# Group norm on transposed 32-blocks by VectorE instead of TensorE, in an fp32-exact adaLN block

## The chip, the cores and the metric

The kernel runs on one NeuronCore of one Trainium2 chip. The metric is device time in microseconds (us) from the first to the last instruction of one execution, with what lies around it. Before the change the median of three runs is 2861.83 us (2860.11 to 2861.95). The engines are TensorE (PE; PEld is its weight load), VectorE (DVE), ScalarE (ACT), GpSimd (POOL) and SyncE (SP, which issues the DMAs).

## The reference, cut to what matters

```python
# x: (2, 4096, 512); two halves, attention-like and feed-forward
h = layernorm(x) * (1 + ca) + sa
xx = prev(h) - h                                   # the token before, minus this one
lin = lambda mix, W: (h + xx * mix) @ W.T          # six projections, 512 x 512 each
r = sigmoid(lin(x_r, W_r));  decay = exp(-softplus(lin(x_w, W_w)))
k = tanh(lin(x_k, W_k));     v = lin(x_v, W_v)
alpha = sigmoid(lin(x_a, W_a));  g = sigmoid(lin(x_g, W_g))
state_t = state_{t-1} * decay_t + (alpha * k * v)_t    # scan along the tokens
m = (r * state).reshape(tokens, 16 heads, 32)
mn = (m - mean32(m)) / sqrt(var32(m) + GN_EPS)         # group norm, groups of 32 features
x = x + ga * ((mn * gn_w + gn_b) * g @ W_out.T + b_out)
x = x + gb * ffn(layernorm(x) * (1 + cb) + sb)         # 512 -> 2048 -> 512, relu
```

## The kernel before, in words

Two stages run one after the other: `attention` (16 blocks of 512 tokens) and `feed_forward` (16 blocks). The change is in `attention` alone. Everything there lies with features on the 128 partitions and 512 tokens along the free dimension, in four chunks `c` of 128 features.

A block runs six phases, one for each projection, in the order w, k, a, v, r, g. Each phase has four **pieces** (one for each 128 input features), so a block has 24, numbered `n` = 0 to 23. A piece is 12 matmuls of 128x512: every fp32 product is three matmuls on a high and a low half (`split_product`, lines 61 to 63). The pieces are made by three engines: ACT scales the token before (`scale_prev`, L622), DVE adds the token itself (`mix_piece`, L868), ACT rounds to the high half (`hi_piece`, L630), DVE takes the rest as the low half (`lo_piece`, L873). `HI_RING = 4` lets the makers be four pieces ahead of PE. The results of a phase leave PSUM through ACT (`out_of_psum`, L660) or, for v, DVE (`use_v`, L891). Six PSUM banks hold them in turn, so the third output of a phase waits until the first output of the phase before has left.

The rest of a block's DVE work is a chain: `use_a`, `use_v`, `scan` (L899), `use_r` (L910), then the group norm. Before the change the group norm goes through PE: `split_rs` (L917, L919) splits the product into halves, `center_chunk` (L492, L493) subtracts the mean by a matmul with a 128x128 matrix, ACT copies it out and squares it (L690, L699), `variance` (L501) sums the squares by matmuls with a 128x4 matrix, `group_root` makes the inverse root on DVE by 12 small instructions, ACT spreads it over 32 columns (`wide`, L704), PE turns it by 16 transposes (`widen`, L511), `normalise` (L934) multiplies. It begins at the end of block i and ends in phase k of block i+1. Then come `gate_y` (L941), `y_hi_chunk`, `y_lo_chunk` and the output product `output(i)`, 48 matmuls that stand between phases v and r of block i+1. `copy_output` (L717) and a DMA store it. The next block's layer norm is done by DVE (L849, L859) and turned by 16 PE transposes (`transpose_x`, L479) in phase r.

Each engine runs its own list in the order in which the code is written, and waits on semaphores. The order is set by hand in a `body` function for each engine; blocks 1 to 14 are a loop. After the last block a tail finishes the group norm, the output product and the first layer norm of the feed-forward stage, one after the other.

Of the kernel before, what the change touches and what calls it, by code (L numbers as in the profile page):

```python
# [22 lines left out]
I32 = mybir.dt.int32  # L23
ACT = mybir.ActivationFunctionType

P = 128
# [6 lines left out]
GPC = P // GROUP  # L33
# [13 lines left out]
GATE_RING = 2  # L47
# [18 lines left out]
def moments_steps(dve, step, steps_before, stats, mean, var_eps, scratch):  # L66
# [9 lines left out]
    dve.tensor_scalar(mean, mean, 0.5, None, ALU.mult).then_inc(step, 1)  # L76
# [5 lines left out]


def inverse_root(dve, step, steps_before, value, root, bits, scratch):

    count = [steps_before]

    def then(instruction):  # L90

        instruction.then_inc(step, 1)
        count[0] += 1
        dve.wait_ge(step, count[0])

    then(dve.tensor_scalar(bits, value.bitcast(I32), 1, None, ALU.logical_shift_right))
    then(dve.tensor_scalar(bits, bits, -1.0, float(0x5F3759DF), ALU.mult, ALU.add))
    for _ in range(NEWTON):
        then(dve.tensor_tensor(scratch, root, root, ALU.mult))
        then(dve.scalar_tensor_tensor(scratch, scratch, -0.5, value, ALU.mult, ALU.mult))  # L100
        then(dve.scalar_tensor_tensor(root, scratch, 1.5, root, ALU.add, ALU.mult))


NEWTON = 3
ROOT_STEPS = 2 + 3 * NEWTON

# [74 lines left out]
def attention(nc, x, o_out, gate_dram, mixes, w_proj, w_out, b_out, gn, cT_in, wmod, w1_view, silu,  # L181
              modulation, hT, w1_raw, identity, centering, group_mean, keep_in, batches, seq):
# [12 lines left out]
    with ExitStack() as ctx:  # L195
# [13 lines left out]
        center_in = sb("center_in", [P, P])  # L209
        center = sb("center", [P, P], F32R)  # L210
# [9 lines left out]
        square = sb("square_wide", [P, 2, TOK])  # L220
        wmod_y = under(nc, "wmod_y", [P, 2, KC, D])

        y_hi = sb("y_hi", [P, KC, TOK], F32R)
        y_lo = sb("y_lo", [P, KC, TOK], F32R)
# [6 lines left out]
        g_mean = sb("g_mean", [P, GPC])  # L231
# [6 lines left out]
        half = sb("half", [P, SUB])  # L238
        state = sb("state", [P, KC])
        stats = sb("stats", [P, SUB, 6])  # L240
        mean = sb("mean", [P, SUB])
# [3 lines left out]
        g_var = sb("g_var", [P, SUB * HEADS])  # L245
        g_rstd = sb("g_rstd", [P, SUB * HEADS])
        g_scratch = sb("g_scratch", [P, SUB * HEADS])
        squares = wides = [square[:, 0], square[:, 1], o_stage[:, 0], o_stage[:, 1]]
# [45 lines left out]
        rs_hi_set = sem("rs_hi_set")  # L294
        rs_lo_set = sem("rs_lo_set")
        center_done = sem("center_done")
        centered = sem("centered")
        squared = sem("squared")
        var_done = sem("var_done")
        g_var_set = sem("g_var_set")  # L300
        root_step = sem("root_step")
        wide_set = sem("wide_set")
        wide_done = sem("wide_done")
        normed = sem("normed")
# [9 lines left out]

        def center_bank(c):
            return aux(0) if c == 0 else aux(1)
# [19 lines left out]
        mod_rows_sb = square[0:batches]  # L336
# [8 lines left out]
        def _(sp):  # L345
# [17 lines left out]
            def body(i):  # L363
                load_x(i + 1)
                for s in range(SUB):
# [5 lines left out]
            loads = [(ident, identity), (center_in, centering), (g_mean, group_mean),  # L371
                     (mix, mixes), (gn_wb, gn), (keep, keep_in)]
# [26 lines left out]
            load_x(blocks, 0)  # L399
            for s in range(SUB):  # L400
                store_o(blocks - 2, s)
            sp.wait_ge(gates_out, 48)
            sp.wait_ge(scanned, KC * blocks)
            for s in range(2):
                sp.wait_ge(o_stored[s], 16 * 2)
            sp.dma_start(decay[:], o_view[0:SUB].rearrange("s p d -> p s d")).then_inc(first_in, 16)
            sp.wait_ge(lo_ready, PIECES * blocks)
            for q in range(2):
                sp.dma_start(mixed_in[:, q], gate_dram[q][:, 0:D].partition_broadcast(P))\
                  .then_inc(first_in, 16)  # L410
# [9 lines left out]
        def _(pe):  # L420
# [42 lines left out]
            def transpose_x(b, c):  # L463
# [4 lines left out]
                if c >= 2:  # L468
                    pe.wait_ge(h_ready, KC * b + c - 1)
                elif isinstance(b, int) and b == 1:  # L470
                    if c == 0:
                        pe.wait_ge(gate_step, GATE_STEPS + 1)
                    else:
                        pe.wait_ge(mod_set, 2)
                elif not isinstance(b, int) or b > 1:
                    pe.wait_ge(out_copied, SUB * (b - 2 if not isinstance(b, int) or b < blocks
                                                  else b - 1) + c + 3)
# [5 lines left out]
            def center_chunk(i, c, after=True):  # L483
                pe.wait_ge(rs_lo_set, KC * i + c + 1)

                if c >= 2:
                    pe.wait_ge(centered, KC * i + c)
                elif after:
                    pe.wait_ge(h_ready, KC * (i + 1) + 4 - c)
                else:  # L490
                    pe.wait_ge(out_copied, SUB * (i - 1) + 4 - c)
                pe.matmul(center_bank(c), center[:], y_hi[:, c, :], start=True, stop=False)  # L492
                pe.matmul(center_bank(c), center[:], y_lo[:, c, :], start=False, stop=True)\  # L493
                  .then_inc(center_done, 1)

            def variance(i, c):

                pe.wait_ge(squared, KC * i + c + 1)
                for s in range(SUB):
                    at = s * HEADS + c * GPC  # L500
                    last = pe.matmul(aux(0)[:, at:at + GPC], squares[c][:, s * P:(s + 1) * P],  # L501
                                     g_mean[:], start=True, stop=True)
                last.then_inc(var_done, 1)

            def widen(j, c):

                pe.wait_ge(wide_set, KC * j + c + 1)
                if c >= 2:
                    pe.wait_ge(normed, KC * j + c - 1)
                for s in range(SUB):  # L510
                    last = pe.transpose(aux(c + 1)[:, s * P:(s + 1) * P],  # L511
                                        wides[c][:, s * P:(s + 1) * P], ident[:])
                last.then_inc(wide_done, 1)

            def output(j):

                pe.wait_ge(w_ready[NP], 1)
                for s in range(SUB):
                    if s < 2:
                        pe.wait_ge(normed, KC * j + s + 3)  # L520
                    else:
                        pe.wait_ge(out_copied, SUB * j + s - 1)
# [9 lines left out]
            def body(i, before, after):  # L532
                first = not before
                project(i, 0, 0)
                if before:
                    variance(i - 1, 1)
                    center_chunk(i - 1, 3)
                project(i, 0, 1)
                if before:
                    variance(i - 1, 2)  # L540
                project(i, 0, 2)
                if before:
                    variance(i - 1, 3)
                project(i, 0, 3)
                project(i, 1, 0)
                project(i, 1, 1)
                if before:
                    widen(i - 1, 0)
                    widen(i - 1, 1)
                project(i, 1, 2)  # L550
                if before:
                    widen(i - 1, 2)
                    widen(i - 1, 3)
# [1022 lines left out]
```

## Time and profile before

| | before |
|---|---|
| median of three runs | 2861.83 us |
| the profiled execution: its time | 2862.65 us |
| its span, first to last instruction | 2860.7 us |
| attention, one block of the loop | 86.02 us, 16 blocks |
| feed-forward stage | from 1449.06 us to the end |
| busy share of the whole span: PE, DVE, ACT, POOL | 98%, 61%, 39%, 16% |
| granted TensorE clock, mean of the span | 0.991 |

A matmul's time in the profile is the time until its result is out, and matmuls overlap, so what a matmul costs PE is read from the distance between two starts. The same holds in a smaller way for DVE and ACT: an instruction begins a little before the one ahead of it has ended, so its cost in a row of work is the distance of the starts.

### The profile page before, as it was taken

The page shows a single profiled execution, that of the slowest core. Times are in us where ns is not written, and L with a number is a line of the kernel's source. Part 1 is how long each engine was busy: PE and PEld are TensorE (multiplying, and loading weights), DVE is VectorE, ACT ScalarE, POOL GpSimd, SP SyncE. Part 2 cuts the span into 40 slices and gives each one's busy share as a digit, 9 for nine tenths or more (in the row PEclk, how much of TensorE's full clock was granted, in tenths as well). Part 3 has the DMA queues.
Part 4 walks back from the last instruction along what each step waited for, and adds up shares of the span by engine and source line. Part 5 has one row for each costly group of instructions (what it writes and reads, how often), then busy time and mean ns, then how long its engine had stood idle before and what let it go on. Part 6 is the DMA issues. An engine that isn't in the chain of part 4 may idle for free.

```text
span 2860.7 us, 37303 instructions
## 1 busy us (share of the span) xinstructions
PE 2810.0 (98%) x12752; PEld 2312.4 (81%) x12752; DVE 1752.7 (61%) x2977; ACT 1109.0 (39%) x1827; POOL 446.3 (16%) x308
## 2 busy tenths in 40 slices
PE   7999999999999999999889999999999999999998
PEld 4688888888888888888778888888888888888887
DVE  7777877787877787877765545544445444445441
ACT  5565666665666565666422111111111111111111
POOL 2100000000000000000033222222222222222221
PEclk9999999999999999999889999999999999999999
DMA  6000000000000000000241122121221111221210
GB/s 223 15 30 16 25 18 29 29 29 15 23 21 29 29 29 15 22 22 30 96 158 43 32 59 56 46 59 16 58 59 48 55 45 28 59 59 44 59 30 15
DMA packets 182401, 126.73 MB, mean 44 GB/s; under 512 B 130136, under 2 KB 130392, under 8 KB 181856
## 3 DMA queue, kind: packets, MB, share of 16 engines
q1 hardware_dynamic: 182368, 126.30, 14.6%
q8 instruction: 19, 0.31, 0.0%
q14 instruction: 14, 0.11, 0.0%
HBM read 76.98 MB, written 33.57 MB: 39 GB/s over the span
## 4 chain that ended last, share of the span: by engine, by line
PE 49%; DVE 1%; issue 0%
PE f_ps L61 16%; PE f_ps L62 16%; PE f_ps L63 16%; DVE h_lo L1423 0%; DVE xn L1440 0%; DVE x2t L1444 0%; DVE xn L1435 0%; DVE w_hi L1477 0%; DVE h_hi L1421 0%
## 5 line engine op out<-in xcount | busy, mean ns | idle before, releaser
L61 PE MATMUL ps<-in_hi,w_hi 128*128 128x512 f32 x1536 | 611.3, 398 | 12.7 <-DVE in_lo L873 4.9
L63 PE MATMUL ps<-in_hi,w_lo 128*128 128x512 f32 x1536 | 600.1, 391 | 0.0
L62 PE MATMUL ps<-in_lo,w_hi 128*128 128x512 f32 x1536 | 599.8, 391 | 0.0
L1352 ACT ACTIVATE hid<-f_ps,b 128x512 f32<-128x512 f32 x256 | 176.3, 689 | 1059.4 <-PE f_ps L63 1059.4
L1430 DVE CAST hid_hi<-hid 128x512 fp32r<-128x512 f32 x256 | 109.7, 428 | 709.9 <-PE f_ps L63 611.4
L1493 POOL TENSOR_TENSOR hid_lo<-hid,hid_hi 128x512 fp32r<-128x512 f32 x256 | 381.1, 1489 | 964.4 <-DVE hid_hi L1430 964.4
L873 DVE TENSOR_TENSOR in_lo<-mixed_in,in_hi 128x512 fp32r<-128x512 f32 x384 | 279.0, 727 | 281.3 <-ACT in_hi L630 281.2
L61 PE MATMUL f_ps<-h_hi,w_hi 128*128 128x512 f32 x1024 | 400.6, 391 | 5.7 <-DVE h_lo L1423 5.7
L62 PE MATMUL f_ps<-h_lo,w_hi 128*128 128x512 f32 x1024 | 400.0, 391 | 0.0
L63 PE MATMUL f_ps<-h_hi,w_lo 128*128 128x512 f32 x1024 | 399.9, 391 | 0.0
L61 PE MATMUL f_ps<-w_hi,hid_hi 128*128 128x512 f32 x1024 | 398.3, 389 | 0.0
L62 PE MATMUL f_ps<-w_lo,hid_hi 128*128 128x512 f32 x1024 | 398.3, 389 | 0.0
L63 PE MATMUL f_ps<-w_hi,hid_lo 128*128 128x512 f32 x1024 | 398.3, 389 | 0.0
L630 ACT ACTIVATE in_hi<-mixed_in 128x512 fp32r<-128x512 f32 x384 | 242.5, 632 | 308.0 <-PE ps L63 282.1
L61 PEld LDWEIGHTS ps<-in_hi,w_hi 128*128 128x128 f32 x1536 | 289.3, 188 | 80.9 <-ACT u L660 10.9
L63 PEld LDWEIGHTS ps<-in_hi,w_lo 128*128 128x128 f32 x1536 | 289.0, 188 | 62.6
L62 PEld LDWEIGHTS ps<-in_lo,w_hi 128*128 128x128 f32 x1536 | 289.6, 189 | 57.5
L868 DVE SCALAR_TENSOR_TENSOR mixed_in<-hT,unmix,mixed_in 128x512 f32<-128x512 f32 x384 | 288.0, 750 | 17.5 <-ACT mixed_in L622 15.6
L622 ACT ACTIVATE mixed_in<-hT,mix 128x512 f32<-128x512 f32 x384 | 273.1, 716 | 10.1 <-DVE in_lo L873 10.0
L61 PEld LDWEIGHTS f_ps<-h_hi,w_hi 128*128 128x128 f32 x1024 | 193.2, 189 | 48.0 <-DVE h_lo L1423 4.2
L63 PEld LDWEIGHTS f_ps<-h_hi,w_lo 128*128 128x128 f32 x1024 | 193.4, 189 | 40.5
L1082 POOL TENSOR_TENSOR rstd<-var_eps,half 128x4 f32<-128x4 f32 x17 | 19.2, 1132 | 1325.0 <-DVE var_eps L78 1325.0
(119 smaller groups left out, 3323.9 us busy)
## 6 DMA issues: line engine op xcount, KB each, us to landing
xt<-in_x SPq DMA_DIRECT2D x17, 1024.0 KB, 5.3
o<-o_stage SPq DMA_DIRECT2D x64, 256.0 KB, 2.0
x2t<-in_x SPq DMA_DIRECT2D x16, 1024.0 KB, 5.3
xn<-o SPq DMA_DIRECT2D x16, 1024.0 KB, 6.2
xn<-hT SPq DMA_DIRECT2D x240, 64.0 KB, 2.3
out<-x2t SPq DMA_DIRECT2D x15, 1024.0 KB, 8.1
wmod_y<-in_wmod SPq DMA_DIRECT2D x4, 1024.0 KB, 10.0
w_raw<-in_W SPq DMA_DIRECT2D x1, 4096.0 KB, 14.0
```

Of the source, the lines that this page charges most:

```text
L61: pe.matmul(acc, a_hi, b_hi, start=first, stop=False)
L62: pe.matmul(acc, a_hi, b_lo, start=False, stop=False)
L63: return pe.matmul(acc, a_lo, b_hi, start=False, stop=last)
L622: act.activation(mixed_in[:, n % F32_RING], hT[:, c, 0:TOK], ACT.Copy, scale=mix[:, n:n + 1]).then_inc(prev_scaled, 1)
L630: act.activation(in_hi[:, n % HI_RING], mixed_in[:, n % F32_RING], ACT.Copy)\
L868: dve.scalar_tensor_tensor(made, hT[:, c, 1:1 + TOK], unmix[:, n:n + 1], made, ALU.mult, ALU.add).then_inc(mix_ready, 1)
L873: dve.tensor_tensor(in_lo[:, n % HI_RING], mixed_in[:, n % F32_RING], in_hi[:, n % HI_RING].bitcast(F32), ALU.subtract)\
L1082: pool.tensor_tensor(rstd[:], var_eps[:], half[:], ALU.pow)\
L1352: act.activation(hid[:, j % 2], up_bank[j % 2], ACT.Relu, bias=b1[:, j:j + 1])\
L1430: dve.tensor_copy(hid_hi[:, j % 2], hid[:, j % 2]).then_inc(hid_hi_set, 1)
L1493: pool.tensor_tensor(hid_lo[:, j % 2], hid[:, j % 2], hid_hi[:, j % 2].bitcast(F32), ALU.subtract).then_inc(hid_lo_set, 1)
```

## The change

Group norm no longer uses PE. DVE turns the product in blocks of 32x32 (`turn`, a DVE transpose), so that the 32 features of a group lie along the free dimension; a block of 512 columns then holds 16 runs of 32. DVE sums the runs (`group_sum`), subtracts the mean (`group_center`), ACT squares (`group_square`), DVE sums again (`group_variance`), GpSimd makes the inverse root with three small instructions for each chunk (`group_rstd`), DVE multiplies (`group_scale`) and turns back (`turn_back`), ACT applies `gn_w` and `gn_b` (`group_affine`).

The output product moves from between phases v and r to between r and g. The transposes of the next block move from phase r to phase g. The layer norm of blocks 1 to 15 moves from DVE to ACT. `GATE_RING` goes from 2 to 4 slots, so that the sigmoids of a and r no longer wait for a slot inside a phase. In the tail the feed-forward's first layer norm and transposes go ahead of the last output product.

```diff
-GATE_RING = 2
+GATE_RING = 4
@@ PE: body(i, before, after)
-                project(i, 0, 0)
-                if before:
-                    variance(i - 1, 1)
-                    center_chunk(i - 1, 3)
...
+                for m in range(2):
+                    for k in range(KC):
+                        project(i, m, k)
...
+                for m in (3, 4):
+                    for k in range(KC):
+                        project(i, m, k)
                 if before:
                     output(i - 1)
...
+                project(i, 5, 0)
                 if after:
                     transpose_x(i + 1, 0)
                     transpose_x(i + 1, 1)
+                project(i, 5, 1)
                 if after:
                     transpose_x(i + 1, 2)
                     transpose_x(i + 1, 3)
-                project(i, 5, 0)
-                project(i, 5, 1)
-                center_chunk(i, 0, after)
                 project(i, 5, 2)
-                center_chunk(i, 1, after)
                 project(i, 5, 3)
-                variance(i, 0)
-                center_chunk(i, 2)
@@ DVE: the new steps
+            def turn(i, c):
+                dve.wait_ge(gate_used, 2 * KC * i + KC + c + 1)
+                dve.transpose(turned[:, c, :], u[:, c, :]).then_inc(blocks_turned, 1)
+            def group_sum(i, c):
+                dve.wait_ge(blocks_turned, KC * i + c + 1)
+                dve.tensor_reduce(g_sum[:, c, :], runs(turned, c), AXIS.X, ALU.add)\
+                   .then_inc(summed, 1)
+            def group_center(i, c):
+                dve.wait_ge(summed, KC * i + c + 1)
+                dve.scalar_tensor_tensor(runs(turned, c), wide(g_sum, c), -1.0 / GROUP,
+                                         runs(turned, c), ALU.mult, ALU.add).then_inc(centered, 1)
+            def group_variance(i, c):
+                dve.wait_ge(squared, KC * i + c + 1)
+                dve.tensor_reduce(g_sum[:, c, :], runs(square, c), AXIS.X, ALU.add)\
+                   .then_inc(var_summed, 1)
+            def group_scale(j, c):
+                dve.wait_ge(g_rstd_set, KC * j + c + 1)
+                dve.tensor_tensor(runs(turned, c), runs(turned, c), wide(g_rstd, c), ALU.mult)\
+                   .then_inc(scaled, 1)
+            def turn_back(j, c):
+                dve.wait_ge(scaled, KC * j + c + 1)
+                dve.transpose(normed[:, c, :], turned[:, c, :]).then_inc(turned_back, 1)
@@ ACT
+            def layer_norm(b, s):
+                act.wait_ge(ln_rstd, 2 * (b + 1))
+                act.activation(xt[:, s, :], xt[:, s, :], ACT.Identity,
+                               bias=negated[:, s:s + 1], scale=rstd[:, s:s + 1])\
+                   .then_inc(xn_ready, 1)
@@ GpSimd
+            def group_rstd(j, c):
+                pool.wait_ge(var_summed, KC * j + c + 1)
+                pool.tensor_tensor(g_var[:, c, :], g_sum[:, c, :], share[:], ALU.mult)\
...
+                pool.tensor_tensor(g_var[:, c, :], g_var[:, c, :], g_eps[:], ALU.add)\
...
+                pool.tensor_tensor(g_rstd[:, c, :], g_var[:, c, :], half[:], ALU.pow)\
@@ the tail, PE
-            center_chunk(last, 3)
-            for c in range(1, KC):
-                variance(last, c)
-            for c in range(KC):
-                widen(last, c)
-            output(last)
             for c in range(KC):
                 transpose_x(blocks, c)
+            output(last)
```

Three places where the change moves instructions. On PE, the seam between two blocks of the loop: the end of phase g, the loop's branch, and the first matmuls of what follows. Before (L501 is `variance`, L492 and L493 are `center_chunk`):

```order
L61 MATMUL ps<-in_hi,w_hi 128x512
L62 MATMUL ps<-in_lo,w_hi 128x512
L63 MATMUL ps<-in_hi,w_lo 128x512
L501 MATMUL ps<-g_mean,square_wide 128x4 x4
L492 MATMUL ps<-y_hi,center 128x512
L493 MATMUL ps<-y_lo,center 128x512
L599 REGISTER_ALU
L599 COMPARE_AND_BRANCH
```

The same place after:

```order
L61 MATMUL ps<-in_hi,w_hi 128x512
L62 MATMUL ps<-in_lo,w_hi 128x512
L63 MATMUL ps<-in_hi,w_lo 128x512
L514 REGISTER_ALU
L514 COMPARE_AND_BRANCH
```

The group norm's matmuls are gone from between the pieces.

On DVE, the end of block 0 (the loop's body has the same order): after the four `use_r`. Before (L910 `use_r`, L917 and L919 `split_rs`, L868 and L873 the next block's pieces):

```order
L910 TENSOR_TENSOR u<-u,gates 128x512
L868 SCALAR_TENSOR_TENSOR mixed_in<-hT,unmix,mixed_in 128x512
L917 CAST y_hi<-u 128x512
L919 TENSOR_TENSOR y_lo<-u,y_hi 128x512
L910 TENSOR_TENSOR u<-u,gates 128x512
L868 SCALAR_TENSOR_TENSOR mixed_in<-hT,unmix,mixed_in 128x512
L873 TENSOR_TENSOR in_lo<-mixed_in,in_hi 128x512
L917 CAST y_hi<-u 128x512
L919 TENSOR_TENSOR y_lo<-u,y_hi 128x512
```

After (L813 `turn`, L823 `group_sum`, L829 `group_center`, L834 `group_variance`, L765 and L770 the pieces):

```order
L807 TENSOR_TENSOR u<-u,gates 128x512
L813 STREAM_TRANSPOSE turned<-u 128x512
L823 TENSOR_REDUCE g_sum<-turned 128x16
L765 SCALAR_TENSOR_TENSOR mixed_in<-hT,unmix,mixed_in 128x512
L829 SCALAR_TENSOR_TENSOR turned<-g_sum,turned 128x512
L823 TENSOR_REDUCE g_sum<-turned 128x16
L765 SCALAR_TENSOR_TENSOR mixed_in<-hT,unmix,mixed_in 128x512
L770 TENSOR_TENSOR in_lo<-mixed_in,in_hi 128x512
L829 SCALAR_TENSOR_TENSOR turned<-g_sum,turned 128x512
L834 TENSOR_REDUCE g_sum<-square_normed 128x16
L765 SCALAR_TENSOR_TENSOR mixed_in<-hT,unmix,mixed_in 128x512
L770 TENSOR_TENSOR in_lo<-mixed_in,in_hi 128x512
```

The next block's first pieces now alternate with the group norm's sums instead of with the split.

On ACT, the end of block 0, up to the sigmoids of phase g, which free the PSUM banks that the next block's phase w needs. Before (L684 `modulated`, L622 `scale_prev`, L630 `hi_piece`, L690 and L699 `center_out` and `center_square`, L660 `out_of_psum`):

```order
L684 ACTIVATE hT<-ps,current 128x512 x2
L622 ACTIVATE mixed_in<-hT,mix 128x512 x2
L630 ACTIVATE in_hi<-mixed_in 128x512
L622 ACTIVATE mixed_in<-hT,mix 128x512
L690 ACTIVATE u<-ps 128x512
L699 ACTIVATE square_wide<-u 128x512
L630 ACTIVATE in_hi<-mixed_in 128x512
L622 ACTIVATE mixed_in<-hT,mix 128x512
L690 ACTIVATE u<-ps 128x512
L699 ACTIVATE square_wide<-u 128x512
L660 ACTIVATE g_sig<-ps 128x512 x2
```

After (L594 `modulated`, L532 `scale_prev`, L540 `hi_piece`, L607 `group_square`, L570 `out_of_psum`):

```order
L607 ACTIVATE square_normed<-turned 128x512
L540 ACTIVATE in_hi<-mixed_in 128x512
L594 ACTIVATE hT<-ps,current 128x512 x2
L532 ACTIVATE mixed_in<-hT,mix 128x512
L607 ACTIVATE square_normed<-turned 128x512
L540 ACTIVATE in_hi<-mixed_in 128x512
L532 ACTIVATE mixed_in<-hT,mix 128x512
L540 ACTIVATE in_hi<-mixed_in 128x512
L532 ACTIVATE mixed_in<-hT,mix 128x512
L570 ACTIVATE g_sig<-ps 128x512 x2
```

The sigmoids now stand behind the third `hi_piece` of the next block, not behind the second.

## Rows read from the trace of the kernel before

**Rows 1.** The page's head: span of the profiled execution.

```profile
span 2860.7 us, 37303 instructions
```

**Rows 2.** Busy time and count of each engine in one block of the loop.

```profile
620.76:706.78 86.02, 85.72 (x409) 71.37 (x408) 65.13 (x116) 53.65 (x93) 1.01 (x1) 1.00 0.07 24
```

**Rows 3.** Timeline of PE (start, duration): two pieces apart, and around transposes.

```profile
701.34 0.39 PE L61 MATMUL ps<-in_hi,w_hi 128*128 128x512 f32 x1
...
704.06 0.39 PE L61 MATMUL ps<-in_hi,w_hi 128*128 128x512 f32 x1
...
706.78 1.04 PE L479 MATMUL ps<-ident,xt 128*128 128x128 f32 x8
...
707.89 0.39 PE L62 MATMUL ps<-in_lo,w_hi 128*128 128x512 f32 x1
```

**Rows 4.** Instructions by line in that block: one of three matmuls of a product.

```profile
L61 PE MATMUL ps<-in_hi,w_hi 128*128 128x512 f32 x96 | 38.1, 397 | 0.3 <-ACT u L660 0.3
...
L61 PE MATMUL ps<-w_hi,y_hi 128*128 128x512 f32 x16 | 6.2, 389 | 0.0
```

**Rows 5.** Who waited for whom in that block: total, times, longest.

```profile
DVE in_lo L873 <- ACT in_hi L630: 17.7, 12, 2.8
ACT in_hi L630 <- PE ps L63: 17.2, 11, 2.4
...
PE ps L61 <- ACT u L660: 0.3, 1, 0.3
```

**Rows 6.** Windows of DVE work: a split, `group_root`, `normalise` with `gate_y`; then layer norm.

```profile
633.68:634.75 1.07, 1.07 (x6) 0.91 (x5) 1.04 (x4) 0.87 (x2) 0.00 (x0) 1.00 0.00 0
653.19:656.34 3.15, 3.15 (x16) 2.56 (x15) 2.64 (x13) 1.94 (x4) 0.00 (x0) 1.00 0.00 0
662.32:663.87 1.55, 1.55 (x9) 1.24 (x8) 1.42 (x4) 0.00 (x0) 0.00 (x0) 1.00 0.00 0
691.93 1.91 DVE L859 TENSOR_SCALAR xt<-xt,mean,rstd 128x512 f32<-128x512 f32 x4
```

**Rows 7.** DVE instructions nearest to the added ones: statistics, a 32x32 transpose, the scan.

```profile
675.49 0.69 DVE L849 BATCH_NORM_STATS2 stats<-xt 128x6 f32<-128x512 f32 x1
676.09 0.73 DVE L868 SCALAR_TENSOR_TENSOR mixed_in<-hT,unmix,mixed_in 128x512 f32<-128x512 f32 x1
...
1516.30 2.48 DVE L1413 STREAM_TRANSPOSE hT<-xn 128x512 f32<-128x512 f32 x4
...
L899 DVE TENSOR_TENSOR_SCAN u<-decay,state,u 128x512 f32<-128x512 f32 x64 | 82.2, 1284 | 2.3
```

**Rows 8.** POOL instructions, and DVE instructions that ran beside them.

```profile
682.64 1.01 POOL L1082 TENSOR_TENSOR rstd<-var_eps,half 128x4 f32<-128x4 f32 x1 [85.02 <-DVE var_eps L78]
682.83 0.69 DVE L885 TENSOR_TENSOR u<-u,gates 128x512 f32<-128x512 f32 x1
...
45.76 4.61 POOL L124 TENSOR_TENSOR w_lo<-w_raw,w_hi 128x2048 fp32r<-128x2048 f32 x1 [13.33 <-ACT w_hi L118]
46.23 4.69 DVE L873 TENSOR_TENSOR in_lo<-mixed_in,in_hi 128x512 fp32r<-128x512 f32 x1 [0.35 <-ACT in_hi L630]
L1493 POOL TENSOR_TENSOR hid_lo<-hid,hid_hi 128x512 fp32r<-128x512 f32 x256 | 381.1, 1489 | 964.4 <-DVE hid_hi L1430 964.4
```

**Rows 9.** Timeline of ACT: sigmoids, a high half, a scale.

```profile
638.57 1.07 ACT L660 ACTIVATE g_sig<-ps 128x512 f32<-128x512 f32 x2
639.53 0.63 ACT L630 ACTIVATE in_hi<-mixed_in 128x512 fp32r<-128x512 f32 x1
640.05 0.72 ACT L622 ACTIVATE mixed_in<-hT,mix 128x512 f32<-128x512 f32 x1
```

**Rows 10.** A block's first matmul; the tail's last copy; the next stage's first DMA.

```profile
641.17 0.40 PE L61 MATMUL ps<-in_hi,w_hi 128*128 128x512 f32 x1
...
1445.00 0.60 ACT L717 ACTIVATE o_stage<-ps 128x512 f32<-128x512 f32 x1 [2.12 <-PE ps L63]
1449.06 0.34 SPq L1228 DMA_DIRECT2D b<-in_b  x1
```

More of the change, by code:

```diff
@@ L81 @@
 MOMENT_STEPS = 6
[L84 to L105, printed above, removed]
 def under(nc, name, shape):
@@ L481, in transpose_x @@
                 last.then_inc(t_done, 1)
[L483 to L513, printed above, removed]
             def output(j):
@@ L518, in output @@
                 for s in range(SUB):
[L519 to L520 removed]
+                    if s < 2 and not (isinstance(j, int) and j == blocks - 1):
+                        pe.wait_ge(h_ready, KC * (j + 1) + s + 3)
+                    elif s < 2:
+                        pe.wait_ge(h_ready, KC * (blocks + 1))
                     else:
@@ L818, in _ @@
             body(last, True, False)
-            for c in (2, 3):
-                center_out(last, c)
-                center_square(last, c)
+            group_square(last, 3)
+            modulated(blocks, range(KC))
             for c in range(KC):
-                wide(last, c)
-            for c in range(KC):
+                group_affine(last, c)
                 y_hi_chunk(last, c)
@@ L827, in _ @@
                 copy_output(last, s)
-            modulated(blocks, range(KC))
         @block.vector
@@ L977, in body @@
                     y_lo_chunk(j, 3)
[L978 to L990 removed]
                 if first:
                     split_lo(4)
[L993 removed]
+                for c in range(KC - 1):
                     use_a(i, c)
                     piece(i, 16 + c)
[L996 to L1000 removed]
+                use_a(i, 3)
+                use_v(i, 0)
+                use_v(i, 1)
+                piece(i, 19)
+                use_v(i, 2)
+                use_v(i, 3)
                 if first:
@@ L1005, in body @@
                     gate_out(dve, gate, gate_raw, bias[:], mod_rows[1], gate_step, GATE_STEPS)
-                for n in range(20, 24):
-                    piece(i, n)
-                use_r(i, 0)
-                use_r(i, 1)
-                split_rs(i, 0)
-                use_r(i, 2)
+                for c in range(KC):
+                    piece(i, 20 + c)
+                    scan(i, c)
+                for c in range(KC):
+                    use_r(i, c)
+                    turn(i, c)
+                    if c > 0:
+                        group_sum(i, c - 1)
@@ L1012, in body @@
+                if not after:
+                    for s in range(SUB):
+                        first_ffn_input(s)
                 if after:
                     mix_piece(i + 1, 0)
-                split_rs(i, 1)
-                use_r(i, 3)
+                group_center(i, 0)
+                group_sum(i, 3)
                 if after:
                     piece(i + 1, 0)
-                split_rs(i, 2)
+                group_center(i, 1)
+                group_variance(i, 0)
                 if after:
@@ L1063, in _ @@
             body(last, True, False)
-            first_ffn_input()
-            group_root(last)
-            for c in range(KC):
-                normalise(last, c)
-                gate_y(last, c)
-            for c in range(KC):
-                y_lo_chunk(last, c)
+            group_variance(last, 3)
             dve.wait_ge(first_step, 3 * SUB)
@@ L1075, in _ @@
             set_current(blocks)
+            for c in range(KC):
+                group_scale(last, c)
+                turn_back(last, c)
             layer_norm(blocks)
+            for c in range(KC):
+                gate_y(last, c)
+                y_lo_chunk(last, c)
         @block.gpsimd
@@ L1088, in body @@
             def body(i, before, after):
-                if not before:
+                if before:
+                    for c in range(KC):
+                        group_rstd(i - 1, c)
+                else:
                     split_lo(3)
@@ L1109, in _ @@
             body(blocks - 1, True, False)
+            for c in range(KC):
+                group_rstd(blocks - 1, c)
             layer_norm_rstd(blocks)
```

375 lines of the change are left out of this document (166 added, 209 removed).

## The prediction

> **What bounds the kernel now.** I read the page's head first, for the span [rows 1], and then one block of the loop, since 14 of the 16 blocks of `attention` are alike. In the 86.02 us of a block PE is busy 85.7, DVE 65.1, ACT 53.7 [rows 2]. A busy PE proves little, as its instructions overlap, so I turned to the waits of the same block: DVE waits 17.7 us for ACT's high half, ACT waits 17.2 us for PE to free a ring slot, and PE waits only 0.3 us, for ACT [rows 5]. The chain of waits thus ends on PE: the makers of pieces are ahead of it and held back by it. DVE has some 21 us to spare.
>
> What PE spends is then read from starts. Two starts that lie 12 matmuls apart are 2.72 us apart [rows 3], 0.2267 each. A block has 96 products for pieces and 16 for the output [rows 4], each of three matmuls: 336, or 76.16 us. Eight transposes with the matmul behind them take 1.11 us [rows 3], which is 0.88 more than one matmul; there are two such groups, 1.77 us. The rest of the block, 86.02 - 76.16 - 1.77 = 8.09 us, is the centering, the variances, the widening and small losses beside them.
>
> **What the change removes on PE.** All of the 8.09 us: the 8 centering matmuls alone are 8 x 0.2267 = 1.81 us, and 32 variance passes and 16 transposes make the rest. The floor of PE is then 77.93 us a block. The whole 8.09 is won only if nobody else is later than PE, which the next steps price.
>
> **DVE, removed and added.** Removed per block: four splits of 1.07, 4.28 us; the inverse root with its waits, 3.15; `normalise`, where the pair with `gate_y` takes 1.55 [rows 6] and a `gate_y` that stays costs about the 0.60 of a plain instruction, so 4 x 0.95 = 3.8; the layer norm, 1.9 [rows 6]. Together 13.1 us.
>
> Added: 24 instructions of 128x512, six for each chunk. The two transposes have a row of their own kind, 2.48 us for four, 0.62 each; for the sums the nearest row is the statistics instruction, whose successor starts 0.60 us later [rows 7]. The center and scale steps read one operand with a repeated column, which no row of DVE shows; bounds are 0.60 and the scan's 1.28 [rows 7]. I take 0.61, as the scan carries each result into the next element and these do not. So 24 x 0.61 = 14.6 us, and 0.2 for each of four `turn` that stands right behind the `use_r` it needs: 15.4. DVE comes to 65.1 - 13.1 + 15.4 = 67.4 us of 77.9, 86%. It remains the faster one.
>
> The Trainium skill, VectorE: DVE Perf Modes, section "The perf-mode tier table (the rule you actually need)", lets a sum and a two-tensor fp32 instruction run at one element a cycle only; with its timings an estimate is 0.69 us each, and DVE would stand at 69.3 us. The trace's 0.69 us is the duration of such an instruction too, but the next one starts 0.60 us after it.
>
> **Does the order of the work hold?** A block's average hides clumps, so I walk one block, T = 0 at its first matmul, with 0.6 us for a step of ACT [rows 9], 0.6 for DVE, 1.3 for a piece on DVE. Pieces 0 to 19 end at 54.4, the output product at 65.3, the g pieces with both groups of transposes at 77.9. DVE's load for each four pieces is 9.2 us (n = 4 to 7), 9.8, 9.9 and 9.8, against PE's 10.9, so it stays at the ring's end up to piece 19. There the output product used to cover the v outputs' way out of PSUM. Now phase r follows v at once: its third output needs the bank of v's first, which PE wants at T = 44.9. `use_v` of chunk 0 is done at 43.4 and of chunk 1 at 44.0, since both stand ahead of piece 19. No stall; without that place they would cost about the 2 us of a piece and a scan.
>
> Pieces 20 to 23 with the four scans take 11 us and end at 57.1, under the output product. `use_r`, `turn` and three sums end at 63.7; DVE then idles until the next block's transposes (T = 68.0) have gone through ACT, at 70.9. From there to the block's end DVE and ACT alternate between the next block's pieces 0 to 3 and the group norm. The low half of piece 0 is ready at 74.2 (wanted at 77.9), of piece 1 at 77.4 (80.6), of piece 2 at 79.8 (83.4). The narrowest place is ACT: the sigmoid of g's first output stands behind the third high half and ends at 79.0; PE wants its bank at 79.3. I take this as no stall, but it is 0.3 us of slack.
>
> GpSimd: a POOL instruction of 512 columns takes 1.49 us and one of 2048 takes 4.61 [rows 8], so some 0.45 us are fixed. The power takes 1.01 us on 4 columns; on 16 it is between 1.0 (all of it fixed) and 4.0 (all by the column). I take 2.7: 0.45 fixed and the rest by the column. A chunk then costs 3.6, all four 14.5, with `group_scale` of chunk 3 some 11 us after its variance sum: hidden even at 5 us a chunk.
>
> ACT gives up 8 instructions (copies out, `wide`) and gets 8 (layer norm, `group_affine`): no change that counts. The fourth gate slot removes ACT's waits for `use_a` and `use_r`, which PE never waited for: nothing by itself.
>
> **The tail.** Before, the last block starts at 641.17 + 8 x 86.02 = 1329.3, and the next stage's first DMA at 1449.06 [rows 10], 119.8 us later. After, by the same walk: g ends at 76.2 (no transposes), the first feed-forward input is added by 72, sums and statistics end at 82, the inverse roots of chunk 3 at 90, the layer norm at 93, transposes and ACT at 97, then four rounds of affine, gate, high and low half of 1.9 us to 105, the output product to 117 and its store to 120.5 (in the row the last copy starts 4.1 us before the next stage [rows 10]). So +0.7, with -7 to +6 from the power's bounds. Moving the transposes ahead of the output product buys little, because ACT's chain for the output now waits behind them.
>
> **The sum.** 14 loop blocks x 8.09 = 113.3; block 0 loses three of its four centerings and one variance, 3 x 0.45 + 0.9 = 2.3; the tail costs 0.7. That is 114.9. The profiled execution took 2862.65 us, 0.8 above the median of the runs: 2862.65 - 114.9 = 2747.8, against the median **2747 us**. Alone, with tail and a start that issues two fewer constant loads, this case spans 2732 to 2762.
>
> **Rivals.**
> 1. The seam stalls PE. If ACT is 1 to 3 us later than the walk at the g sigmoids, each loop block loses as much: 14 to 42 us back, 2761 to 2789. For it: only 0.3 us of slack, and PE's one wait in a block now is on ACT [rows 5]. Against it: ACT is idle over a third of the block.
> 2. GpSimd holds DVE. One low half lasted 4.69 us instead of 0.69 beside a POOL instruction of 4.61 [rows 8]. POOL gets 12 more instructions a block, 14.5 us (8 to 20 by the bounds). Were DVE held for all of it, it would need 67.4 + 14.5 = 81.9, 4 us over PE's floor: 56 us back, 2803 (2747 to 2880 by the bounds). Against it: beside the power at 682.64 a two-tensor instruction took its usual 0.69 [rows 8], and with 16 columns POOL hardly reads. The Trainium skill, GPSIMD Engine Reference, section 8, "Key points", says that GpSimd shares its SBUF interfaces with VectorE and contends with instructions of two SBUF inputs; the 4.69 us agrees.
> 3. Slower: DVE becomes the bound. If the added instructions cost the scan's 1.28 and its gap, 1.32 in all, DVE needs 65.1 - 13.1 + 24 x 1.32 + 0.8 = 84.5, and with the 3 us that it idles for other reasons than the high half, 87.5: +1.5 x 14 = 21 us, and some 15 more in the tail, about 2898. It decides from (86.0 - 3 - 52.8) / 24 = 1.26 us an instruction. Against it: transposes are known at 0.62.
> 4. PE's gain is not there, because the removed work lay in gaps that PE has anyway: about 2860. Against it: PE waits 0.3 us in a block.
>
> **How the numbers follow.** Forecast 0.65; seam 0.15; GpSimd 0.10; DVE as the bound 0.08; no gain 0.02. The likeliest gives 2747. For 8 in 10 the range goes from 2732 over the seam case to 2790: 0.65 and 0.15, less what lies below, plus the lower part of the GpSimd case. A measurement of this kernel tells about 0.2%, 6 us. Faster: 0.65 + 0.15 + 0.09 = 0.89; slower: 0.08 and 0.01 of the GpSimd case, 0.09; same 0.02.
>
> **What would show it.** A loop block of 78 us with PE waiting under 0.5 us; DVE busy near 67 in it, still waiting for ACT's high half by some 8 us; sums and broadcast steps that start 0.6 us apart; DVE's durations unchanged beside POOL; the g sigmoids ending just before phase w's third output starts. Wrong would be a PE wait for a low half or for ACT's g of over 1 us a block, or added DVE instructions over 0.8 us.

## The result, and the profile after

The changed kernel takes 2763.26 us (median of four runs, 2761.75 to 2764.05) against 2861.21 us before (four runs, 2860.11 to 2861.95). The ratio is 0.9657, with a 95% interval of 0.9641 to 0.9674. It is faster by 98 us; the forecast was 2747 us, so 16 us of the forecast gain are missing.

The head of the page after, against [rows 1]:

```profile
span 2761.5 us, 35490 instructions
...
PE 2691.9 (97%) x11856; PEld 2207.5 (80%) x11856; DVE 1794.3 (65%) x2916; ACT 1120.6 (41%) x1823; POOL 703.1 (25%) x519
```

I cut the span at a row that every block has, ACT's copy of the last token at the start of `modulated`, and asked for busy time and clock from one copy to the next (stretch, length, busy us of PE, PEld, DVE, ACT, POOL, granted clock, DMA share, GB/s). The first row is block 1, the second a later loop block, which answers to [rows 2]:

```profile
112.68:203.65 90.97, 81.15 (x336) 65.28 (x336) 80.53 (x128) 56.14 (x95) 21.96 (x15) 0.92 0.06 21
281.63:359.61 77.98, 77.98 (x354) 64.74 (x353) 67.44 (x112) 54.59 (x94) 17.06 (x14) 1.00 0.07 27
```

The loop block is what was forecast: 77.98 us (77.93), DVE 67.44 (67.4), PE busy all of it. Block 1 runs the same code and takes 13.0 us more between the two copies, at a granted clock of 0.92. The account of the whole span, from the first matmul of a block to that of the next:

| | before | after | change | forecast |
|---|---|---|---|---|
| start, to block 1 | 124.0 | 125.6 | +1.6 | -2.3 |
| block 1 | 87.0 | 90.1 | +3.1 | -8.1 |
| blocks 2 to 14 | 1118.6 | 1013.7 | -104.9 | -105.2 |
| last block and tail | 119.5 | 121.3 | +1.8 | +0.7 |
| feed-forward | 1411.6 | 1410.8 | -0.8 | 0 |

So 15 of the missing 16 us lie in block 0 and block 1. PE's waits of over 0.5 us there, from the second gate row on, and the start of one stretch at a lower clock, from the timeline of PE (start, duration, in brackets the idle time before and what ended it):

```profile
106.44 0.76 PE L61 MATMUL ps<-in_hi,w_hi 128*128 128x512 f32 x1 [5.44 <-issue]
...
125.61 0.79 PE L61 MATMUL ps<-in_hi,w_hi 128*128 128x512 f32 x1 [3.85 <-DVE in_lo L770]
126.20 0.63 PE L62 MATMUL ps<-in_lo,w_hi 128*128 128x512 f32 x1
126.63 0.63 PE L63 MATMUL ps<-in_hi,w_lo 128*128 128x512 f32 x1
...
130.01 0.79 PE L61 MATMUL ps<-in_hi,w_hi 128*128 128x512 f32 x1 [1.48 <-ACT g_sig L570]
146.89 0.50 PE L61 MATMUL ps<-in_hi,w_hi 128*128 128x512 f32 x1 [3.53 <-ACT decay L570]
160.67 0.50 PE L61 MATMUL ps<-in_hi,w_hi 128*128 128x512 f32 x1 [0.97 <-ACT u L570]
```

The four waits between the two copies make 9.8 us. Counted as in the table, from the first matmul of block 1 (125.61) to that of block 2 (215.66), three of them lie in block 1: 6.0 of the 12.1 us that it takes over a loop block's 77.98. The other 6.1 us go for the most part with the clock's lower level, 1.2 GHz: from 126.20 to 134.02 us, behind the 3.85 us wait, and from 148.43 to 151.42 us, just behind the 3.53 us wait, matmuls start 0.427 us apart instead of 0.227. Who made PE wait is read from DVE and POOL in the same stretch. DVE first:

```profile
97.51 0.37 DVE L127 TENSOR_SCALAR modulation<-ps 128x4 f32<-128x4 f32 x4 [8.51 <-PE ps L116]
101.09 0.68 DVE L143 COPY o_stage<-ps 2x512 f32<-2x512 f32 x1 [3.21 <-issue]
...
135.52 4.69 DVE L770 TENSOR_TENSOR in_lo<-mixed_in,in_hi 128x512 fp32r<-128x512 f32 x1 [0.98 <-ACT in_hi L540]
...
143.61 0.70 DVE L839 TENSOR_TENSOR turned<-turned,g_rstd 128x512 f32<-128x512 f32 x1 [2.81 <-POOL g_rstd L1026]
```

and POOL:

```profile
135.04 4.62 POOL L100 TENSOR_TENSOR w_lo<-w_raw,w_hi 128x2048 fp32r<-128x2048 f32 x1 [58.38 <-ACT w_hi L94]
139.62 0.67 POOL L1020 TENSOR_TENSOR g_var<-g_sum,share 128x16 f32<-128x16 f32 x1
```

Two things are to be seen. Ahead of piece 20 of block 0, DVE takes the second modulation (L127) and the second gate row (L143), which PE now makes behind phase r; it idles 8.5 and 3.2 us for them. And GpSimd's split of `W_out` (L100), which block 0 also did before, now stands at the head of POOL's queue in front of the inverse roots of block 0, and holds a low half of DVE for 4.69 us.

### The profile page after: what moved, and what is told of

Its sections match the earlier page's. It is cut to its first block, busy times and chain, and to the rows that moved or that the text cites. A ratio compares the mean times of both kernels' runs of the same rounds, so it can differ in the third digit from the quotient of the medians.

```text
span 2761.5 us, 35490 instructions
## 1 busy us (share of the span) xinstructions
PE 2691.9 (97%) x11856; PEld 2207.5 (80%) x11856; DVE 1794.3 (65%) x2916; ACT 1120.6 (41%) x1823; POOL 703.1 (25%) x519
## 4 chain that ended last, share of the span: by engine, by line
PE 50%; DVE 1%; issue 0%
PE f_ps L61 17%; PE f_ps L62 17%; PE f_ps L63 17%; DVE h_lo L1374 0%; DVE xn L1391 0%; DVE x2t L1395 0%; DVE xn L1386 0%; DVE w_hi L1428 0%; DVE h_hi L1372 0%
## 5 line engine op out<-in xcount | busy, mean ns | idle before, releaser
L765 DVE SCALAR_TENSOR_TENSOR mixed_in<-hT,unmix,mixed_in 128x512 f32<-128x512 f32 x384 | 290.9, 758 | 89.7 <-ACT mixed_in L532 88.8
L540 ACT ACTIVATE in_hi<-mixed_in 128x512 fp32r<-128x512 f32 x384 | 242.7, 632 | 224.4 <-PE ps L63 194.5
L770 DVE TENSOR_TENSOR in_lo<-mixed_in,in_hi 128x512 fp32r<-128x512 f32 x384 | 277.3, 722 | 50.5 <-ACT in_hi L540 48.2
L532 ACT ACTIVATE mixed_in<-hT,mix 128x512 f32<-128x512 f32 x384 | 273.1, 715 | 9.9 <-DVE in_lo L770 9.8
L62 PEld LDWEIGHTS f_ps<-h_lo,w_hi 128*128 128x128 f32 x1024 | 192.9, 188 | 39.6
```

The lines of the kernel that those rows point to most:

```text
L62: pe.matmul(acc, a_hi, b_lo, start=False, stop=False)
L532: act.activation(mixed_in[:, n % F32_RING], hT[:, c, 0:TOK], ACT.Copy, scale=mix[:, n:n + 1]).then_inc(prev_scaled, 1)
L540: act.activation(in_hi[:, n % HI_RING], mixed_in[:, n % F32_RING], ACT.Copy)\
L765: dve.scalar_tensor_tensor(made, hT[:, c, 1:1 + TOK], unmix[:, n:n + 1], made, ALU.mult, ALU.add).then_inc(mix_ready, 1)
L770: dve.tensor_tensor(in_lo[:, n % HI_RING], mixed_in[:, n % F32_RING], in_hi[:, n % HI_RING].bitcast(F32), ALU.subtract)\
```

## The experiments

**Theory**: these two places, both in block 0's code, cost the missing 16 us. **Rivals**: one of them alone; the cost is spread over the loop (roots, seam); it is in the tail. The first four kernels tell them apart.

The rows back between v and r, in the first block alone:

```diff
@@ PE
...
+                for k in range(KC):
+                    project(i, 3, k)
+                if first:
+                    turn_modulation(1)
+                    pe.wait_ge(wmod_in["gate"], 32)
+                    gate_rows(pe, mod_rows[1], wmod_tile["gate"], silu, gate_rows_done)
+                for k in range(KC):
+                    project(i, 4, k)
```

> In the first block alone, TensorE turns the second modulation and computes the second gate row between phases v and r, as before the change, not behind r. Theory 'late rows' (in the first block VectorE stands idle from 88.98 to 101.09 us, 12 us, because it meets these two steps ahead of pieces 20 to 23, and the group norm of block 0 then runs late into block 1): VectorE reaches piece 20 at about 94 instead of 105 us, and the kernel takes 2750 to 2756 us against 2763. Theory 'W_out's split' (block 1 is long because GpSimd's 4.6 us split stands ahead of the inverse roots, whatever came before): the first block gets shorter but block 1 keeps its 90 us, 2757 to 2760. Theory 'spread' (the missing 16 us lie in the 14 loop blocks or the tail): 2761 to 2765.

Measured: 2752.64 us (2751.78 to 2753.51). DVE no longer idles 12 us there; the split still stands ahead of the roots:

```profile
89.42 0.68 DVE L143 COPY o_stage<-ps 2x512 f32<-2x512 f32 x1 [0.94 <-DVE modulation L127]
...
102.04:191.98 89.94, 81.31 (x349) 65.77 (x349) 79.53 (x126) 56.01 (x95) 21.96 (x15) 0.96 0.06 21
```

Block 0's copy comes at 102.04 instead of 112.68 us, 10.6 us earlier; block 1 keeps 89.9 us. The late rows are worth 10.6 us, all in block 0.

The split of `W_out` early (ACT's high half moves, GpSimd follows):

```diff
                     split_hi(5)
                     rows_out(1)
+                    split_hi(NP)
...
-                    split_hi(NP)
                     act.wait_ge(gates_out, 48)
```

> ScalarE makes the high half of W_out behind phase a of block 0 instead of at the block's end, so GpSimd splits W_out at about 77 to 82 us, far ahead of the inverse roots of block 0, which it now delays by some 5.6 us. Theory 'late rows': little, 2760 to 2763, since the roots were late anyway. Theory 'W_out's split': block 1 shortens from 90 us to 82 to 85, 2755 to 2758. A loss is possible if the split holds VectorE's low halves at 77 to 82 us where TensorE needs them: up to 2766.

Measured: 2756.32 us (2754.14 to 2759.13), 6.9 us less. Block 1:

```profile
112.98:195.05 82.07, 77.09 (x340) 63.02 (x338) 76.50 (x128) 54.42 (x95) 17.05 (x14) 0.98 0.06 23
```

Block 0 is unchanged, block 1 is 8.9 us shorter; some 2 us of this are given back behind the loop, which was not followed. The split is a second, separate loss.

Both edits:

> Both edits of the start together. If the missing 16 us are one chain that begins with the late rows and is lengthened by the split, both together give more than their sum: block 1 comes down to 78 to 80 us and the kernel to 2744 to 2750. If only one of the two counts, the time is that one's, 2750 to 2758. If the missing time is spread over the loop or in the tail, 2760 to 2764.

Measured: 2745.26 us (2744.55 to 2747.05), 18.0 us less; the two alone make 10.6 + 6.9 = 17.5. They add and nothing more, so the part of the expectation that made one chain of them fell. With both the kernel stands 2 us under the forecast.

A second cure for the late rows, to make sure that DVE's idle time is their price and not their place on PE: PE as changed, DVE's two steps behind the scans.

```diff
-                if first:
-                    take_modulation(1)
...
                 for c in range(KC):
                     piece(i, 20 + c)
                     scan(i, c)
+                if first:
+                    take_modulation(1)
...
```

> The other cure for the late rows: TensorE keeps its order of the change, and VectorE, in the first block alone, makes pieces 20 to 23 and the scans first and takes the second modulation and gate row behind them. Theory 'late rows' (VectorE idles 12 us for steps that it meets too early): pieces 20 to 23 come 12 us earlier, the 4.6 us of modulation and gate row stay on VectorE's way behind the scans; 2750 to 2757 us, like the first edit. If instead TensorE's own place of the rows is what costs, no change: 2761 to 2765.

Measured: 2751.93 us (2751.75 to 2753.85), the same as the first cure.

The tail alone:

```diff
@@ PE
+            output(last)
             for c in range(KC):
                 transpose_x(blocks, c)
-            output(last)
@@ DVE, last block: first_ffn_input behind the centering and the sums, each scale behind its root
-                if not after:
-                    for s in range(SUB):
-                        first_ffn_input(s)
...
             group_variance(last, 3)
+            first_ffn_input(0)
+            first_ffn_input(1)
+            group_scale(last, 0)
+            turn_back(last, 0)
+            first_ffn_input(2)
...
```

> The tail alone: the last block's output product stands ahead of the transposes of the next stage's input, VectorE centers the groups and sums the squares ahead of the first feed-forward input (7.6 us), and the steps behind each inverse root follow it at once. Theory of the prediction (the order of transposes and output buys little, GpSimd's inverse roots set the end): 0 to -3 us, 2760 to 2764. Rival read from the trace after (VectorE's 7.6 us stand ahead of the roots, 17.7 us of TensorE idle wait for the layer norm, and the output waits behind the transposes): the tail falls from 121.3 to 104 to 109 us, the kernel to 2746 to 2751.

Measured: 2749.86 us (2748.99 to 2750.11), 13.4 us less. In the tail of the changed kernel PE's longest wait is 17.7 us, for the layer norm, ahead of the transposes; its output product starts behind them at 1331.19 us; and the roots begin behind 7.6 us of DVE's work for the next stage:

```profile
1304.34 0.60 POOL L1020 TENSOR_TENSOR g_var<-g_sum,share 128x16 f32<-128x16 f32 x1 [61.49 <-DVE g_sum L834]
...
1323.39 4.01 PE L449 MATMUL ps<-ident,xt 128*128 128x128 f32 x16 [17.68 <-DVE xt L756]
...
1350.72 0.34 SPq L1179 DMA_DIRECT2D b<-in_b  x1
```

With the tail reordered the roots begin 7.7 us earlier and the output product at 1313.49, 17.7 us earlier, where it waits for y's low halves:

```profile
1296.62 0.60 POOL L1037 TENSOR_TENSOR g_var<-g_sum,share 128x16 f32<-128x16 f32 x1 [54.30 <-DVE g_sum L840]
...
1313.49 0.77 PE L61 MATMUL ps<-w_hi,y_hi 128*128 128x512 f32 x1 [8.28 <-DVE y_lo L861]
...
1336.08 0.34 SPq L1196 DMA_DIRECT2D b<-in_b  x1
```

All three edits together, the fastest version:

> The three edits together: second modulation and gate row ahead of phase r, W_out's split early, and the tail in the new order. The start lies in blocks 0 and 1 and the tail in the last block, 1000 us apart: if they share nothing, the gains add, 18.0 + 13.4 us, and the kernel takes 2730 to 2734 us. If both only removed the same kind of idle stretch of TensorE at a lower clock, less: 2735 to 2745.

Measured: 2731.55 us (2730.73 to 2732.57), 31.7 us under the change alone, where the parts make 18.0 + 13.4 = 31.4. The ratio to the kernel before is 0.9543 (0.953 to 0.9556). Its block 1 is still 5.4 us over a loop block (PE waits there 2.75 us for a sigmoid of g and 1.51 for a low half, at a granted clock of 0.98); that was not followed further:

```profile
102.15:185.51 83.36, 79.10 (x349) 64.81 (x349) 76.55 (x127) 54.53 (x94) 17.05 (x14) 0.98 0.06 23
185.51:263.49 77.98, 77.98 (x354) 64.74 (x353) 67.45 (x112) 54.55 (x94) 17.05 (x14) 1.00 0.08 27
```

The other six kernels test steps of the prediction in the loop, each on the changed kernel. First the place of the output product:

```diff
@@ PE; ACT's copies of the output and the last block's stores move too
...
+                for k in range(KC):
+                    project(i, 3, k)
                 if before:
                     output(i - 1)
...
+                for k in range(KC):
+                    project(i, 4, k)
...
```

> The group norm stays on VectorE, but the output product stands between phases v and r again, as before the change (ScalarE copies the output out before pieces 20 to 22; in the last block the stores of the output go ahead of the wait for the scans). In a loop block the low half of y's last chunk ends at 329.94, 7 us before phase v ends, so the product itself would not wait. Theory 'place does not matter' (the gain is TensorE's removed work alone): 2760 to 2766 us. Theory 'cover' (the output product is what hides the scans, use_r, the turns and the sums ahead of the next block; without it pieces 20 to 23 wait for ring slots that phase r frees, the sums end at about T = 73 instead of 64, and the seam's 13.6 us behind them end 4 to 9 us after T = 77.9): 82 to 87 us a block, 2820 to 2890 us.

Measured: 2834.03 us (2833.37 to 2834.58), 71 us more. A loop block takes 82 us, and PE waits 2.7 us in it for the sigmoid of g and 0.6 for a low half:

```profile
367.80:449.70 81.90, 78.59 (x354) 64.59 (x353) 67.26 (x113) 54.45 (x94) 17.06 (x14) 1.00 0.07 26
```

Some 55 us are lost in the loop, 14 more in the tail. So 71 of the 98 us hang on the move and not on PE's removed work alone, as long as DVE keeps the order that was made for the new place; with DVE's old order the old place was not tried.

Sixteen idle DVE instructions in each loop block, behind pieces 4 to 7:

```diff
@@ DVE: one of them; four stand behind each of pieces 4 to 7
...
+                    dve.tensor_tensor(rows_sb[:, q % 2], w_hi[:, 0, 0].bitcast(F32),
+                                      w_hi[:, 0, 1].bitcast(F32), ALU.subtract)                       .then_inc(pad_step, 1)
...
```

> 16 idle VectorE instructions of 128x512 f32 are added to each of the 14 loop blocks, four behind each of pieces 4 to 7, with an output that nobody reads: about 9.8 us a block. Theory 'average' (VectorE has 67.4 of 78.0 us, so 77.2 still fits): no change, 2760 to 2768 us. Theory 'clump' (only the lead over TensorE at the place counts: the low half of piece 8 is ready 6.6 us before TensorE wants it): 3 to 4 us a block are lost, 2803 to 2820 us.

Measured: 2873.62 us (2871.23 to 2874.11), 110 us more, 7.9 us in a loop block. 'Average' is out; 'clump' has the sign and half the size. PE's waits in one block:

```profile
328.81 0.50 PE L61 MATMUL ps<-in_hi,w_hi 128*128 128x512 f32 x1 [1.21 <-DVE in_lo L771]
333.15 0.49 PE L61 MATMUL ps<-in_hi,w_hi 128*128 128x512 f32 x1 [1.28 <-DVE in_lo L771]
337.56 0.79 PE L61 MATMUL ps<-in_hi,w_hi 128*128 128x512 f32 x1 [2.75 <-ACT u L571]
```

The low halves cost 2.5 us, near the walk. The 2.75 us were not in it: ACT's `tanh` of k stands in ACT's list behind a high half that waits 2.31 us for DVE's late `mix_piece` (L541, at 332.53) and three `group_affine`, and starts at 336.93. What is left of the 7.9 us goes with a granted clock of 0.96 to 0.98 in these blocks.

Eight of the same in DVE's idle stretch ahead of the next block's first piece:

> 8 idle VectorE instructions of 128x512 f32 a loop block (4.9 us), all in the one place where VectorE idles for 6.2 us, between the last sum and the first piece of the next block. Both theories: no change, 2760 to 2768 us, as 4.9 is under 6.2. If the seam has no slack at all, as the prediction's 0.3 us would nearly have it, any lateness there costs 14 times: 2770 and more.

Measured: 2763.48 us (2762.5 to 2764.92), no change, loop blocks at 77.98. The same 0.6 us instruction is free here and costly some 15 us later. DVE still idles 1.42 us behind the eight, so nothing after them comes later: the gap is free, and the slack of the seam behind it was not tried.

Two gate slots again:

```diff
-GATE_RING = 4
+GATE_RING = 2
@@ ACT: the last high half of y and the last two sigmoids of a move
...
```

> Two gate slots again instead of four. With two, ScalarE's sigmoids of a and r wait for VectorE's use of the slots, so y's last high half is made ahead of the third sigmoid of a, and the fourth sigmoid stands behind piece 16. The prediction's step ('nothing by itself'): 2760 to 2768 us. Rival: ScalarE held behind VectorE's use_a and use_r is late for the next block's pieces, 1 to 3 us a block: 2777 to 2805.

Measured: 2777.37 us (2776.52 to 2777.64), 14 us more. ACT's last two sigmoids of r wait for `use_r`, and the copies of the output behind them come late:

```profile
433.82 0.60 ACT L570 ACTIVATE gates<-ps 128x512 f32<-128x512 f32 x1 [2.95 <-DVE u L809]
435.06 0.60 ACT L570 ACTIVATE gates<-ps 128x512 f32<-128x512 f32 x1 [0.64 <-DVE u L809]
435.56 1.08 ACT L622 ACTIVATE o_stage<-ps 128x512 f32<-128x512 f32 x2
...
436.20 0.50 PE L61 MATMUL ps<-w_hi,y_hi 128*128 128x512 f32 x1 [0.56 <-ACT o_stage L622]
...
363.80:442.60 78.80, 78.24 (x353) 64.57 (x353) 67.36 (x112) 54.41 (x94) 17.06 (x14) 1.00 0.07 27
```

PE waits 0.6 us for such a copy, and a block takes 0.9 us more. The rival holds, at the lower end of its range.

The power replaced by a product:

```diff
-                pool.tensor_tensor(g_rstd[:, c, :], g_var[:, c, :], half[:], ALU.pow)\
+                pool.tensor_tensor(g_rstd[:, c, :], g_var[:, c, :], half[:], ALU.mult)\
```

> GpSimd multiplies instead of raising to the power -0.5, so the inverse roots are wrong and each is some 2.7 us shorter. Prediction's step (the roots are hidden in a loop block, and only the tail and, as seen since, block 1 wait for them): loop blocks stay at 78.0 us; in block 1 VectorE's waits of 2.8, 1.6, 1.6 and 0.3 us for the roots shrink, and the tail's layer norm comes some 4.7 us earlier: 2752 to 2757 us. If the roots held the loop by even half a microsecond, 7 us more: below 2750.

Measured: 2753.85 us (2753.65 to 2754.6), 9.4 us less: block 1 is 5.6 us shorter (85.40), the tail 4.4, the loop block stays at 77.98:

```profile
113.11:198.51 85.40, 79.68 (x339) 64.58 (x337) 80.31 (x128) 56.25 (x95) 11.36 (x15) 0.94 0.06 22
198.51:276.49 77.98, 77.98 (x354) 64.72 (x353) 67.45 (x112) 54.56 (x94) 7.43 (x14) 1.00 0.07 27
```

The roots are hidden in the loop and nowhere else.

A wide POOL instruction behind each root:

```diff
                         group_rstd(i - 1, c)
+                        if after:
+                            pool.tensor_tensor(rows_sb[:, c % 2], w_hi[:, 0, 0].bitcast(F32),
+                                               w_hi[:, 0, 1].bitcast(F32), ALU.subtract)
```

> Behind each of the four inverse roots of a loop block GpSimd does one instruction more, 128x512 f32 with two inputs (1.49 us before) and an output that nobody reads. Theory 'held' (a two-input instruction of VectorE lasts as long as such an instruction beside it, as at 4.69 us before): VectorE loses some 0.8 us at each, 3 to 4 us a block, and the last root comes at T = 18.3, 3.2 us later than VectorE asks for it; its lead over TensorE there is 6.6 us, so 0 to 1 us a block, 2763 to 2778 us. Theory 'no contention': the late root alone, 2760 to 2765 us, and VectorE's durations stay at 0.69. If the lead is not there, 6 us a block: about 2850.

Measured: 2790.3 us (2788.9 to 2791.52), 27 us more, a loop block 79.5 us (1.5 more) and block 1 7.6 more. Beside each of the four, one DVE instruction is held; the first of them, and PE's one wait:

```profile
383.15 1.52 POOL L1037 TENSOR_TENSOR rows_sb<-w_hi 128x512 f32<-128x512 f32 x1
383.44 1.79 DVE L829 SCALAR_TENSOR_TENSOR turned<-g_sum,turned 128x512 f32<-128x512 f32 x1
...
406.50 0.50 PE L61 MATMUL ps<-in_hi,w_hi 128*128 128x512 f32 x1 [1.17 <-ACT u L570]
```

'Held' is right in its mechanism (1.79 instead of 0.68, 4 x 1.1 us a block). Its range was too low, since the lead that I took was that of the low halves, and ACT's `tanh` behind `group_affine` has less.

## Why the prediction was right, and where it was wrong

- **PE's floor** (8.09 us a block, 77.93 left) is right: 77.98 in 13 of 14 loop blocks, 104.9 us of 105.2.
- **DVE's price** is right: 67.44 us for 67.4. The added instructions start 0.57 to 0.64 us apart, the broadcast ones included; `turn` waits under 0.1 us, not 0.2. The rows of a loop block:

```profile
351.72 0.71 DVE L813 STREAM_TRANSPOSE turned<-u 128x512 f32<-128x512 f32 x1
352.36 0.65 DVE L807 TENSOR_TENSOR u<-u,gates 128x512 f32<-128x512 f32 x1
353.04 0.71 DVE L813 STREAM_TRANSPOSE turned<-u 128x512 f32<-128x512 f32 x1
353.68 0.64 DVE L823 TENSOR_REDUCE g_sum<-turned 128x16 f32<-128x512 f32 x1
354.24 0.68 DVE L807 TENSOR_TENSOR u<-u,gates 128x512 f32<-128x512 f32 x1
```

- **The walk through the loop block** held where PE is concerned: no stall. DVE idles from T = 64.5 to 70.7 (forecast 63.7 to 70.9). But DVE waits only 2.5 us for ACT's high halves, not 8: of 77.9 us with 67.4 busy only 10.5 are left, which cannot hold both the idle stretch of 7.2 and these 8. The two waits in a loop block:

```profile
DVE mixed_in L765 <- ACT mixed_in L532: 6.2, 1, 6.2
DVE in_lo L770 <- ACT in_hi L540: 2.5, 7, 0.8
```

- **The roots**: a power takes 3.1 us for the 2.7 taken, a chunk 4.0 for 3.6, and the loop hides them, as said.
- **The terms that failed are the start's**: 'block 0 loses three of its four centerings and one variance, 2.3', and '14 loop blocks x 8.09'. I priced block 0 by what leaves it, and did not walk it as I walked the loop block. The change also moves the second gate row behind r there, and puts POOL's roots behind a split that was there before and hurt nobody. Measured: +1.6 and +3.1 us where -2.3 and -8.1 were forecast. The experiments give 10.6 us to the rows and 6.9 to the split, 17.5 for the 15.1 that the table misses there. That the kernel with both cures comes so near to 2747 us is partly luck: block 1 then begins at 114.4 us, 9.6 earlier than before the change for the 2.3 forecast (the old block 0 had 6.1 us of PE waits, from 92.90 to 109.64 us, which went too), and it is 4.2 us shorter for the 8.1 forecast.
- **The fourth gate slot** is not 'nothing by itself': 0.9 us a block. With the output product right behind r, ACT's wait for a slot delays the copies that PE waits for. It was no term of the sum, which had the four slots.
- **The tail** came within 1 us of the 120.5 forecast, and its steps within 3 us of the walk's. I called its order of little worth; the order tried here, with DVE's own order changed too, is worth 13.4 us.
- **Rivals.** The seam did not stall: in a loop block the first of the two sigmoids of g below ends at 372.14 us, 0.8 us before PE wants its bank with the seventh matmul of the next block (372.98), for the 0.3 of the walk. With the output back in its old place PE does wait there, 3.3 us a block. GpSimd does hold DVE, not by the powers, beside which a low half of DVE keeps 0.69 us, but by wide instructions: in the first blocks by the splits, before the change too (4.69 beside 4.62 in block 1), and four times a block in the last experiment. The Trainium skill, GPSIMD Engine Reference, section 8, "Key points", has the contention of two-input VectorE instructions with GpSimd; the runs agree, and beside the 16-column instructions of the roots no hold is to be seen. DVE as the bound: no.

```profile
371.56 1.06 ACT L570 ACTIVATE g_sig<-ps 128x512 f32<-128x512 f32 x2
...
372.98 0.39 PE L61 MATMUL ps<-in_hi,w_hi 128*128 128x512 f32 x1
```

## What to carry to other kernels

A loop block's price says nothing of the first block that runs the same code: walk the unrolled start with the new order too, and ask of every step that is moved there who meets it too early. A step that goes to an engine's queue is late by all that already stands in that queue, even when that engine is idle three quarters of the time. Slack has a place: 4.9 us of added work were free in one gap, and 9.8 us cost 7.9 where the average still had 10 to give.

## What the runs showed of the hardware

- A DVE instruction with two inputs that starts beside a wide one of GpSimd is held: it ends 0.55 us after that one (1.79 us with 1.23 us of 1.52 left, 4.69 with 4.14 of 4.62 left). One that starts 0.32 us before the wide one keeps 0.69 us (a low half in the last experiment), and so does a low half beside a 16-column power.
- GpSimd's power on 128x16 takes 2.9 to 3.5 us, on 128x4 1.0 us. A product in its place takes 9.6 us off POOL's busy time of a block (7.43 for 17.05), 2.4 for each power.
- TensorE ran at 1.2 GHz (starts 0.427 us apart) behind a 3.85 us wait, from 126.20 to 134.02 us, with a second wait of 1.48 us in between, and for about 3 us shortly after it resumed from a 3.53 us wait, from 148.43 us on. So a stall costs more than its idle time: the four waits of 9.8 us and the slower matmuls behind them make 15.9 us.
